# A decoder kernel of two layers: waits moved to their uses, result loads put between tile loads, GpSimd's deviations and dispatches reordered

## Chip, cores and metric

One NeuronCore of a Trainium2 chip runs the whole program as one launch. The metric is device time in microseconds, the median of several executions. Instructions are written for five engines that run side by side and meet only on semaphores: TensorE (PE in the profile, its weight loads PEld), VectorE (DVE), ScalarE (ACT), GpSimd (POOL) and SyncE (SP, which issues transfers). GpSimd also issues indirect transfers, which gather or scatter rows by a list of row numbers.

## The reference, cut to what matters

The input x has 2 sequences of 1024 tokens with 256 features. Each of six blocks adds its result to x and normalizes the sum (subtract the mean, divide by the deviation).

```python
x = _layernorm(x + _L0_attn_ref(x, ...))     # causal self-attention, 16 heads
x = _layernorm(x + _L0_xattn_ref(x, ctx, ...))
x = _layernorm(x + _L0_ffn_ref(x, ...))      # mixture: 8 experts, 2 for a token, and a shared one
x = _layernorm(x + _L1_attn_ref(x, ...))     # recurrence: state = decay * state + K, gated by R
x = _layernorm(x + _L1_xattn_ref(x, ctx, ...))
x = _layernorm(x + _L1_ffn_ref(x, ...))      # mixture: 16 experts, 4 for a token, and 2 shared ones
```

In the last mixture a token's scores are sigmoid(x @ w_gate.T); 2 of 4 groups of experts are allowed, the best 4 experts are taken, and their results are weighted and added to the shared experts' result.

## The kernel before

The tokens lie in 16 tiles of 128 rows. The stages follow each other, each in a block of its own, and a block ends with a barrier of all engines: self-attention, the first cross-attention, the first mixture (`moe0_stage`), the recurrence together with the second cross-attention (`recurrent_stage`), and the second mixture (`moe1_stage`). In front of some blocks a small one clears used semaphores (L68). Within a block each engine has its own written-out list of instructions and runs it in order; a wait holds up all that is behind it on that engine.

**First mixture (L1185).** TensorE first waits for the gate's weights and bias (L1701, semaphore `w_in`), turns eight tiles in two groups of four (L1608, `turn_four`), scores them (L1618), and goes on with the other two groups. VectorE chooses experts and lists which rows each expert gets; meanwhile TensorE does half of the shared expert. Then 39 items of 128 rows each are gathered, multiplied and stored by GpSimd: `keep_result` (L1339) scatters an item's result, `fetch` (L1334) gathers the rows of the one after the next three. After the last, GpSimd computes reciprocal deviations in six parts (`spread`, L1356) as VectorE delivers the variances.

**Recurrence and second cross-attention (L1798).** The order of the work is a plan (`recurrent_plan`, L1763), a list of steps that every engine walks through, doing the parts that are its own; a quarter is four tiles. At the head SyncE loads the columns (`cols`: scales, mixing factors, decay) and the weights `w`, both on the semaphore `w_in`, then seven small arrays on `x_in` (the context, its weights, biases, the mask). GpSimd writes the constants of the later routing (`route.constants`, L2281) and then turns VectorE's moments (step "st") into deviations and shifts (L1903 to L1906). ScalarE waits for `w_in` to reach 32 (L1940), computes decay and first (L1941, L1942), then normalizes four tiles (L1952). TensorE turns them (L2121), ScalarE evacuates (L1956), GpSimd takes differences of neighbouring tokens ("df", L1923), VectorE mixes (L2021, steps "mk", "mv", "mr"), TensorE multiplies ("k", "v", "r", L2146). Between them stands the context's product ("kt", L2126, which waits for all seven small arrays), its masks on GpSimd (L1926 to L1929) and on VectorE ("km", L2028). At the end VectorE chooses experts for the first half of the tokens and locates their places; "sx" steps are GpSimd's first dispatches: `route.scatter` (L2300) scatters the 128 rows of a tile to their places in the array `Xd1`, and a short memset that is waited for stands behind each. The plan's end reads:

```python
put(("dn", 3, 0), ("lc", 0, 0), ("sx", 0, 2))
put(("o", 3, 0), ("sx", 2, 3))
```

so scatters 0 and 1 come ahead of GpSimd's deviations for the first half of the last quarter (step "o" 3 0), and scatter 2 between these and the deviations of the second half ("o" 3 1). ScalarE's last normalizing (L1992) waits for the latter.

**Second mixture (L2401).** GpSimd scatters the other 29 of the 32 dispatches of the first half of the tokens, with five index lists written between them (L2531 to L2536, awaited by VectorE as `listed`, L2670), then the 32 of the second half: 13 alone, the rest between stores. SyncE waits for all 32 of the first half (L2503) and then loads 47 tiles of two items each (`load`, L2505), four deep: load q waits until TensorE has turned tile q - 4. TensorE's loop over q turns h of the pair before (L2879), multiplies up (L2868), turns the next tile (L2857), multiplies down (L2896); ScalarE evacuates into six result buffers (L2604), and GpSimd scatters each item's result into `Yd1a` or `Yd1b`, by halves of the tokens (`keep_result`, L2546). The first half ends in pair 23. In front of load 33 SyncE waits for all stores of the first half and issues all eight loads of their results (`fetch_results(0)`, L2514). VectorE weighs them into the tiles in pairs 30 to 45 (L2717), two instructions a pair, and measures each finished tile (L2724, L2725). GpSimd computes the deviation of the first four tiles behind the stores of pair 40, and VectorE scales them (`norm(0)`, L2731) at its own pair 40:

```python
if q == FROM + 10:     # FROM is 30; in GpSimd's loop and in VectorE's
    spread(0)          # norm(0) in VectorE's
```

After the loop come the shared experts for the second half (products L2626, `shared_product` 4 to 7), the second half's results, and five more deviations and scalings; `norm(1)` stands ahead of the products 4 and 5, and the deviations 1 to 5 follow each other on GpSimd.

Of the kernel before, what the change touches and what calls it, by code (L numbers as in the profile page):

```python
# [15 lines left out]
P = 128  # L16
# [1168 lines left out]
def moe0_stage(nc, a, G, W):  # L1185
# [105 lines left out]
    with nc.Block() as block:  # L1291
# [21 lines left out]
        def _(pool):  # L1313
# [33 lines left out]
            for u in range(N):  # L1347
                keep_result(u)
                if u + NX < N:
                    pool.wait_ge(xt_ready, u + 1)  # L1350
                    fetch(u + NX)

# [243 lines left out]
        def _(pe):  # L1596
# [104 lines left out]
            pe.wait_ge(w_in, 32)  # L1701
            turn_four(0)
            turn_four(1)
            score(0)
# [58 lines left out]
def recurrent_plan():  # L1763
# [22 lines left out]
    put(("o", 3, 0), ("sx", 2, 3))  # L1786
# [11 lines left out]
def recurrent_stage(nc, a, G, experts1, route):  # L1798
# [52 lines left out]
    w_in, x_in, set_up, consts = sem("w_in"), sem("x_in"), sem("set_up"), sem("consts")  # L1851
    row_ready = sem("row_ready")
# [30 lines left out]
    with nc.Block() as block:  # L1883

        @block.sync
        def _(sp):
            sp.dma_start(cols[:, :, :], a["rwkv_cols"]).then_inc(w_in, 16)
            sp.dma_start(w[:, :, :, :], a["rwkv_w"]).then_inc(w_in, 16)
            for to, name in ((wkT, "xk1"), (ctxT, "ctxT"), (wq, "xq1"), (ctx, "ctx")):
                sp.dma_start(to[:, :, :], a[name]).then_inc(x_in, 16)  # L1890
            sp.dma_start(bk[:, :], a["bk1"]).then_inc(x_in, 16)
            sp.dma_start(bq[:, :], a["bq1"]).then_inc(x_in, 16)
            sp.dma_start(m_i[:, :], a["mask1"].rearrange("b k -> (b k)").partition_broadcast(P)).then_inc(x_in, 16)
            experts1.prefetch(sp, a)

        @block.gpsimd
        def _(pool):
# [10 lines left out]
            route.constants(pool, ch)  # L1908
# [5 lines left out]
            for what, q, k in PLAN:  # L1914
# [10 lines left out]
                if what == "kt" and k == 0:  # L1925
                    pool.wait_ge(x_in, 16 * 7)  # L1926
                    ch.link(pool.tensor_copy(m_f[:, :], m_i[:, :]))
                    ch.link(pool.tensor_scalar(scale[:, :], m_f[:, :], float(D) ** -0.5, None, ALU.mult))
                    pool.tensor_scalar(hide[:, :], m_f[0:1, :], 0.0, -1e9, ALU.is_equal, ALU.mult).then_inc(set_up, 1)  # L1929
                    pool.wait_ge(set_up, 1)  # L1930
# [8 lines left out]
        def _(act):  # L1939
            act.wait_ge(w_in, 32)  # L1940
# [56 lines left out]
        def _(dve):  # L1997
# [10 lines left out]
            for what, q, k in PLAN:  # L2008
# [5 lines left out]
                if what in ("mk", "mv", "mr"):  # L2014
                    n = ("mk", "mv", "mr").index(what)
                    dve.wait_ge(w_in, 32)
# [96 lines left out]
        def _(pe):  # L2113
            for what, q, k in PLAN:
# [120 lines left out]
class Route1:  # L2235
# [4 lines left out]
    def __init__(self, nc, W):  # L2240
# [35 lines left out]
        self.where = sb("where", [P, HALVES, K * TH])  # L2276
        self.consts, self.hot_ready = sem("consts"), sem("hot_ready")
# [3 lines left out]
    def constants(self, pool, ch):  # L2281
# [14 lines left out]
        pool.iota(self.eye_e[:, :], pattern=[[1, E]], base=0, channel_multiplier=0, allow_small_or_imprecise_dtypes=True)  # L2296
        pool.iota(self.item[:, :], pattern=[[1, R]], base=0, channel_multiplier=0,
# [103 lines left out]
def moe1_stage(nc, a, G, W, route, out):  # L2401
# [10 lines left out]
    SCATTERS, SENT = TH * K, 3  # L2412
# [17 lines left out]
    lanes, order = flat_ga[:, AT:AT + P], flat_ga[:, AT + P:AT + P + M2]  # L2430
    AT += P + M2
    edges = flat_ga[:, AT:AT + HALVES * (R + 1)].rearrange("p (n b) -> p n b", n=HALVES)
    AT += HALVES * (R + 1)
    spare, own = flat_ga[:, AT:AT + R], flat_ga[:, AT + R:AT + R + 1]
    AT += R + 1
# [25 lines left out]
    listed, marked, turned_round, inv_ready = sem("listed"), sem("marked"), sem("turned_round"), sem("inv_ready")  # L2461
# [31 lines left out]
    with nc.Block() as block:  # L2493

        @block.sync
        def _(sp):
# [11 lines left out]
            def fetch_results(n):  # L2508
                results = Yd[n][1:T * K // HALVES + 1, :].rearrange("(r s p) c -> p r s c", r=K, p=P)
                wait_stored(sp, n, N - 1)  # L2510
                for s in range(TH):
                    if n:
                        sp.wait_ge(weighed, s + 1)
                    sp.dma_start(ga[:, s, :, :], results[:, :, s, :]).then_inc(gathered[s], 16)  # L2514
# [12 lines left out]
        def _(pool):  # L2527
            ch = Chain(pool, c_pool)
            pool.memset(half[:, :], -0.5)
            route.scatter(pool, ch, G, Xd, 0, SENT, SENT + 4, route.rest[:, :])  # L2530
            pool.iota(lanes, pattern=[[1, P]], base=0, channel_multiplier=0, allow_small_or_imprecise_dtypes=True)  # L2531
            pool.iota(order, pattern=[[1, M2]], base=0, channel_multiplier=0, allow_small_or_imprecise_dtypes=True)
            pool.iota(edges, pattern=[[P * R, HALVES], [P, R + 1]], base=0, channel_multiplier=0,
                      allow_small_or_imprecise_dtypes=True)
            pool.iota(spare, pattern=[[P, R]], base=P * M2 + 1, channel_multiplier=1, allow_small_or_imprecise_dtypes=True)
            pool.iota(own, pattern=[[1, 1]], base=1, channel_multiplier=1, allow_small_or_imprecise_dtypes=True  # L2536
                      ).then_inc(listed, 1)
            route.scatter(pool, ch, G, Xd, 0, SENT + 4, SCATTERS, route.rest[:, :])
# [24 lines left out]
            for q in range(N):  # L2563
# [3 lines left out]
                if q == FROM + 10:  # L2567
                    spread(0)
            for n in range(1, len(NORMS)):
# [46 lines left out]
        def _(dve):  # L2616
# [53 lines left out]
            dve.wait_ge(listed, 1)  # L2670
# [84 lines left out]
            norm(1)  # L2755
            shared_product(4)
            shared_product(5)
            shared_product(6)
# [355 lines left out]
```

## Time and profile before

| | us |
|---|---|
| median of 3 executions | 1433.16 |
| lowest and highest | 1427.81, 1433.29 |
| the profiled execution | 1432.78 |
| its span, first to last instruction | 1431.0 |
| TensorE busy | 1218.9 (85%) |
| VectorE busy | 734.5 (51%) |
| ScalarE busy | 527.8 (37%) |
| GpSimd busy | 489.5 (34%) |

The profile records one execution. Times of rows are microseconds from the span's start. What lies around the span is 1.78 us. TensorE is busy for 85% of the span, so most stages are set by it; where it stands still, another engine or a transfer sets the end. The mean granted clock of TensorE is 0.916 of its full speed.

### The profile page before, as it was taken

How to read it: one execution, taken by the hardware profiler on the slowest of the kernel's cores; microseconds unless marked ns; L12 is line 12 of the kernel's file. 1: busy time of each engine (PE TensorE's matmuls, PEld its weight loads, DVE VectorE, ACT ScalarE, POOL GpSimd, SP SyncE). 2: the span in 40 equal slices, each digit the busy share in tenths (PEclk: the TensorE clock that was granted, in tenths of full speed). 3: DMA queues.
4: the chain of work that ended last, by engine and by line, in shares of the span. 5: the costliest groups of instructions: out<-in, count | busy, mean ns of one | idle time of the engine just before them, and what ended most of it. 6: DMA issues, size and time to landing. Idle time of an engine off the chain costs nothing. (4 is left out here: it accounts for less than half of the span.)

```text
span 1431.0 us, 22627 instructions
## 1 busy us (share of the span) xinstructions
PE 1218.9 (85%) x6707; PEld 801.1 (56%) x6748; DVE 734.5 (51%) x1958; ACT 527.8 (37%) x995; POOL 489.5 (34%) x989
## 2 busy tenths in 40 slices
PE   6689898998868869999999999993988568988793
PEld 3244444444445468766767676882556436876662
DVE  4667676667165426122222222484776585534557
ACT  1267676776656513122222222322343101222220
POOL 6333333221433320122222222112331488876641
PEclk9589999999989959999999999996998588999997
DMA  3970000000000054101010101305000025557423
GB/s 132 332 270 2 1 0 1 0 0 1 1 1 1 1 216 182 35 32 35 30 38 30 38 30 34 129 1 223 31 0 1 30 88 177 162 163 251 132 98 123
DMA packets 61512, 109.23 MB, mean 76 GB/s; under 512 B 7329, under 2 KB 48802, under 8 KB 58466
## 3 DMA queue, kind: packets, MB, share of 16 engines
q1 hardware_dynamic: 50082, 77.03, 15.6%
q0 software_dynamic: 11328, 30.95, 6.1%
q8 instruction: 51, 0.84, 0.2%
q14 instruction: 51, 0.42, 0.1%
HBM read 65.61 MB, written 42.34 MB: 75 GB/s over the span
## 5 line engine op out<-in xcount | busy, mean ns | idle before, releaser
L1389 ACT ACTIVATE f_work<-f_bank,f_ub 128x128 f32<-128x128 f32 x312 | 84.8, 382 | 241.6 <-DVE f_work L1515 221.9
L494 ACT ACTIVATE att_PT<-att_ST 128x1024 f32<-128x1024 f32 (+1 forms) x192 | 147.8, 809 | 64.0 <-PE att_ST L608 32.5
L527 DVE CUSTOM_DVE_ANT_0 att_junk<-att_RB,att_causal_q 128x128 f32<-128x128 f32 (+3 forms) x256 | 120.9, 487 | 58.4 <-PE att_RB L590 46.3
L1697 PE MATMUL f_bank<-wd_down,f_work 128*128 x624 | 141.2, 380 | 0.5 <-ACT f_work L1389 0.5
L1677 PE MATMUL f_bank<-wu_up,f_work 128*128 x312 | 140.5, 593 | 0.7 <-DVE f_work L1501 0.7
L590 PE MATMUL att_RB<-att_kT,att_qT 96*128 96x512 bf16 (+3 forms) x384 | 121.0, 354 | 23.2 <-DVE att_mx L527 7.2
L1697 PEld LDWEIGHTS f_bank<-wd_down,f_work 128*128 128x128 f32 x624 | 115.6, 190 | 14.7 <-issue 0.7
L1339 POOL DMA_INDIRECT Yd<-f_work,f_inv x39 | 38.5, 987 | 236.6 <-DVE f_work L1515 236.6
L1507 DVE COPY f_work<-f_bank 128x512 f32<-128x512 f32 x78 | 54.0, 692 | 120.2 <-PE f_bank L1677 120.2
L2868 PE MATMUL f_bank<-w_w,f_xT 128*128 x376 | 98.3, 407 | 6.3 <-DVE f_xT L2692 3.6
L590 PEld LDWEIGHTS att_RB<-att_kT,att_qT 96*128 96x128 bf16 x384 | 33.8, 98 | 115.6 <-issue 38.6
L531 DVE TENSOR_REDUCE att_mx<-att_RB 128x1 f32<-128x512 f32 x128 | 88.0, 688 | 17.2 <-PE att_RB L590 16.5
L605 PE MATMUL att_ST<-att_qT,att_kT 128*128 128x512 bf16 (+3 forms) x353 | 93.5, 324 | 2.7 <-ACT att_PT L494 1.5
L1677 PEld LDWEIGHTS f_bank<-wu_up,f_work 128*128 128x128 f32 x312 | 56.3, 190 | 56.8 <-issue 56.8
L2868 PEld LDWEIGHTS f_bank<-w_w,f_xT 128*128 128x128 f32 x376 | 71.0, 199 | 25.4 <-issue 17.0
L2306 POOL DMA_INDIRECT Xd<-g_x,r_pos x64 | 70.3, 1098 | 37.0 <-DVE r_pos L2372 19.1
L620 PE MATMUL att_OT<-att_PT,att_vst 128*32 128x512 f32 (+3 forms) x768 | 82.5, 501 | 0.0
L427 POOL TENSOR_SCALAR att_negm<-att_rowmax 128x8 f32<-128x8 f32 x32 | 7.9, 246 | 197.0 <-DVE att_rowmax L535 197.0
L1515 DVE TENSOR_TENSOR f_work<-f_bank,f_db 128x256 f32<-128x256 f32 x39 | 16.6, 425 | 109.7 <-PE f_bank L1697 109.7
L1334 POOL DMA_INDIRECT f_work<-Xd,f_inv x39 | 38.0, 976 | 85.3 <-PE f_bank L1655 73.7
L2546 POOL DMA_INDIRECT Yd1b<-f_yo,f_inv x47 | 46.5, 989 | 39.7 <-ACT f_yo L2604 28.9
L2594 ACT ACTIVATE f_g<-f_bank 128x256 f32<-128x256 f32 x47 | 18.0, 383 | 113.4 <-PE f_bank L2868 113.4
(480 smaller groups left out, 2382.6 us busy)
## 6 DMA issues: line engine op xcount, KB each, us to landing
Xd<-g_zero SPq DMA_DIRECT2D x1, 12032.0 KB, 38.2
f_xin<-Xd SPq DMA_DIRECT2D x47, 256.0 KB, 2.9
wu_up<-up_w SPq DMA_DIRECT2D x9, 1024.0 KB, 14.2
wd_down<-down_w SPq DMA_DIRECT2D x9, 1024.0 KB, 18.2
w_w<-w SPq DMA_DIRECT2D x6, 768.0 KB, 10.0
wu_up<-Yd SPq DMA_DIRECT2D x16, 256.0 KB, 6.0
f_ga<-Yd1a SPq DMA_DIRECT2D x8, 512.0 KB, 9.7
f_ga<-Yd1b SPq DMA_DIRECT2D x8, 512.0 KB, 7.5
```

Of the source, the lines that this page charges most:

```text
L494: act.activation(buf[:, :, 0:w], ST[:, 2 * (k % 2):2 * (k % 2) + 2, 0:w], ACT.Exp, scale=float(HD) ** -0.5).then_inc(exp_done, 1)
L527: dve.tensor_tensor_reduce(junk[:, k % RING, 0:w], RB[:, bank, 0:w], G.causal_q[:, 512 - w:512], 1.0, LOWEST, ALU.add, ALU.max, to).then_i ...
L531: dve.tensor_reduce(to, RB[:, bank, :], AX_X, ALU.max).then_inc(bank_free[bank], 1)
L590: pe.matmul(RB[:, bank, 0:w], qT[1 - p][0:MROW, r, t * P:(t + 1) * P], kT[1 - p][0:MROW, 512 * c:512 * c + w], start=True, stop=True).then ...
L605: mm = pe.matmul(to[:, 0:512 - off], kT[p][:, kt * P:(kt + 1) * P], qT[p][:, r, 512 * c + off:512 * c + 512], start=True, stop=not diag)
L620: mm = pe.matmul(OT[32 * r:32 * r + 32, off:512], vst[p][:, kt, :], PT[k % 4][:, h, 0:512 - off], start=(kt == 0), stop=(kt == 4 * c + 3))
L1389: last = act.activation(hT[:, m, :], bank[:, TB_ + m // 4, (m % 4) * P:(m % 4 + 1) * P], ACT.Gelu, bias=ub[:, ds(e, 1), m])
L1507: dve.tensor_copy(h[:, 512 * n:512 * n + 512], bank[:, UB + n, :]).then_inc(up_done, 1)
L1677: mm = pe.matmul(bank[:, UB + n, :], xT[:, u % 2, kk, :], W.up[:, ds(e, 1), kk, 512 * n:512 * n + 512].rearrange("p o c -> p (o c)"), star ...
L1697: mm = pe.matmul(bank[:, YB + u % 2, 0:D], hT[:, m, :], W.down[:, ds(e, 1), m, :].rearrange("p o c -> p (o c)"), start=(m == 0), stop=(m = ...
L2306: pool.indirect_dma_start(Xd[:, :], bass.IndirectOffsetOnAxis(self.pos[:, n, r, s:s + 1], 0), G.x_sb[:, self.W.TH * n + s, :], None).then_ ...
L2868: mm = pe.matmul(bank[:, UB + p, 2 * F * i:2 * F * (i + 1)], xT[:, p, i, kk, :], w13[:, ds(e, 1), kk, :].rearrange("p o f -> p (o f)"), st ...
```

## The change

Eight edits are made, none to what is computed.

- First mixture: GpSimd drains its pipeline behind the last store. TensorE waits for the gate's weights behind the first two groups of transposes, ahead of the first scores.
- Recurrence: the columns have a semaphore of their own, `cols_in`. ScalarE and VectorE wait for it; TensorE's products wait for the weights alone. The routing's constants go from the head of GpSimd's list to the step "kt" 0, and take in the five index lists, which get tiles of their own.
- The dispatch: the step ("sx", 2, 3) is gone, so the second mixture scatters 30 of 32 and starts with number 2, with no lists between and no `listed`.
- Second mixture: one result load of the first half stands behind each of the tile loads 31 to 38. The first deviation stands behind the stores of pair 36. GpSimd drains its pipeline behind the second deviation. VectorE's `norm(1)` stands behind the products 4 and 5.

```diff
@@ moe0_stage
                     fetch(u + NX)
+            pool.drain()
...
-            pe.wait_ge(w_in, 32)
             turn_four(0)
             turn_four(1)
+            pe.wait_ge(w_in, 32)
             score(0)
@@ recurrent_plan
     put(("dn", 3, 0), ("lc", 0, 0), ("sx", 0, 2))
-    put(("o", 3, 0), ("sx", 2, 3))
@@ recurrent_stage
+    cols_in = sem("cols_in")
...
-            sp.dma_start(cols[:, :, :], a["rwkv_cols"]).then_inc(w_in, 16)
+            sp.dma_start(cols[:, :, :], a["rwkv_cols"]).then_inc(cols_in, 16)
...
-            route.constants(pool, ch)
             ch.done(pool.memset(half[:, :], -0.5))
...
                 if what == "kt" and k == 0:
+                    route.constants(pool, ch)
                     pool.wait_ge(x_in, 16 * 7)
...
-            act.wait_ge(w_in, 32)
+            act.wait_ge(cols_in, 16)
...
-                    dve.wait_ge(w_in, 32)
+                    dve.wait_ge(cols_in, 16)
...
-                        pe.wait_ge(w_in, 32)
+                        pe.wait_ge(w_in, 16)
@@ Route1.constants
+        pool.iota(self.lanes[:, :], pattern=[[1, P]], ...)
+        pool.iota(self.order[:, :], pattern=[[1, self.W.K * TH]], ...)
+        pool.iota(self.edges[:, :, :], pattern=[[P * R, self.W.HALVES], [P, R + 1]], ...)
+        pool.iota(self.spare[:, :], pattern=[[P, R]], base=P * self.W.K * TH + 1, channel_multiplier=1, ...)
+        pool.iota(self.own[:, :], pattern=[[1, 1]], base=1, channel_multiplier=1, ...)
@@ moe1_stage
-    SCATTERS, SENT = TH * K, 3
+    SCATTERS, SENT = TH * K, 2
...
             for q in range(N):
-                if q == FROM - 1 + NX:
-                    fetch_results(0)
                 load(q)
-            fetch_results(1)
+                if 0 <= q - FROM - 1 < TH:
+                    fetch_result(0, q - FROM - 1)
+            for s in range(TH):
+                fetch_result(1, s)
...
-            route.scatter(pool, ch, G, Xd, 0, SENT, SENT + 4, route.rest[:, :])
-            pool.iota(lanes, ...)
...
-            pool.iota(own, ...).then_inc(listed, 1)
-            route.scatter(pool, ch, G, Xd, 0, SENT + 4, SCATTERS, route.rest[:, :])
+            route.scatter(pool, ch, G, Xd, 0, SENT, SCATTERS, route.rest[:, :])
...
-                if q == FROM + 10:
+                if q == FROM + 6:
                     spread(0)
-            for n in range(1, len(NORMS)):
+            spread(1)
+            pool.drain()
+            for n in range(2, len(NORMS)):
                 spread(n)
...
-            dve.wait_ge(listed, 1)
...
-            norm(1)
             shared_product(4)
             shared_product(5)
+            norm(1)
             shared_product(6)
```

`fetch_result(n, s)` is `fetch_results(n)` for one s: for s 0 it first waits for all stores of half n, for the second half also until VectorE has weighed tile s of the first.

## Rows read from the trace of the kernel before

**Rows 1.** Waits over the whole span: waiting line, releaser, total us, times, longest us

```profile
POOL f_rstd L1356 <- DVE f_mv L1544: 50.4, 6, 15.0
...
PE f_bank L2857 <- DMA f_xin<-Xd: 18.0, 2, 12.9
...
DVE f_acc L2731 <- POOL f_rstd L2554: 16.1, 3, 8.4
```

**Rows 2.** The chain that ended last, its first piece of work: start, us, what

```profile
1390.46 3.70 PE f_bank L2825 x8
```

**Rows 3.** Timeline, head of the first mixture: start, us, engine, line, what, idle before

```profile
513.68 0.10 POOL L1315 MEMSET f_half<- 128x4 f32 x1 [2.05 <-POOLq L68]
...
516.69 3.68 PE L1608 MATMUL f_bank<-g_ident_f,g_x 128*128 128x128 f32 x16 [12.90 <-DMA f_gb<-gate_b]
```

**Rows 4.** Timeline, head of the recurrent stage

```profile
979.38 0.35 SPq L1887 DMA_DIRECT2D rx_cols<-rwkv_cols  x1
...
983.00 0.25 POOL L1906 TENSOR_SCALAR rx_shift<-rx_shift 128x4 f32<-128x4 f32 x1
...
983.60 0.43 SPq L1893 DMA_DIRECT2D rx_m_i<-mask  x1
...
985.04 0.20 ACT L1941 ACTIVATE rx_decay<-rx_cols 128x2 f32<-128x2 f32 x1 [4.37 <-DMA rx_w<-rwkv_w]
...
986.66 2.06 ACT L1952 ACTIVATE rx_xn<-g_x,rx_shift,rx_rstd 128x256 f32<-128x256 f32 x4
...
989.89 1.91 PE L2126 MATMUL rx_R<-rx_ctxT,rx_wkT 128*128 128x128 f32 x8
...
993.05 4.13 DVE L2021 SCALAR_TENSOR_TENSOR rx_xm<-rx_diff,rx_cols,rx_xt 128x512 f32<-128x512 f32 x6 [10.38 <-POOL rx_diff L1923]
```

**Rows 5.** Transfers: what, queue, KB each, median us from issue to landing

```profile
rx_m_i<-mask SPq DMA_DIRECT2D x1, 64.0 KB, 4.8
...
rx_cols<-rwkv_cols SPq DMA_DIRECT2D x1, 7.0 KB, 1.6
```

**Rows 6.** Timeline, end of the recurrent stage and dispatch in the second mixture

```profile
1128.74 1.07 POOL L2306 DMA_INDIRECT Xd<-g_x,r_pos  x1 [0.46 <-issue]
...
1130.04 0.23 POOL L1903 TENSOR_SCALAR rx_rstd<-rx_mv 128x2 f32<-128x2 f32 x1
...
1139.08 0.96 POOL L2306 DMA_INDIRECT Xd<-g_x,r_pos  x1 [0.28 <-POOL r_rest L112]
...
1141.03 1.76 DVE L2639 TENSOR_TENSOR f_ga<-r_where,f_ga 128x1536 f32<-128x1536 f32 x1 [0.51 <-POOL f_ga L2536]
1141.17 2.48 POOL L2306 DMA_INDIRECT Xd<-g_x,r_pos  x1 [0.17 <-issue]
...
1180.83 17.10 SPq L2505 DMA_DIRECT2D f_xin<-Xd  x8
```

**Rows 7.** Timeline, expert loop of the second mixture, pairs 30 to 43

```profile
1296.02 9.22 SPq L2514 DMA_DIRECT2D f_ga<-Yd1a  x8
...
1307.68 0.38 PE L2879 MATMUL f_bank<-g_ident_f,f_h 128*128 128x128 f32 x2
...
1322.88 0.38 PE L2879 MATMUL f_bank<-g_ident_f,f_h 128*128 128x128 f32 x2
...
1339.80 0.18 DVE L2725 BATCH_NORM_AGGREGATE f_mv<-f_st 128x2 f32<-128x6 f32 x1
...
1340.44 0.96 POOL L2546 DMA_INDIRECT Yd1b<-f_yo,f_inv  x1 [0.28 <-POOL r_rest L112]
...
1348.38 0.38 PE L2879 MATMUL f_bank<-g_ident_f,f_h 128*128 128x128 f32 x2
...
1358.54 1.38 DVE L2731 TENSOR_SCALAR f_acc<-f_acc,f_mv,f_rstd 128x256 f32<-128x256 f32 x4 [8.40 <-POOL f_rstd L2554]
...
1369.67 0.38 PE L2879 MATMUL f_bank<-g_ident_f,f_h 128*128 128x128 f32 x2
```

**Rows 8.** Timeline, behind the expert loop

```profile
1390.46 3.70 PE L2825 MATMUL f_bank<-r_xTf,w_w 128*128 128x512 f32 x8 [1.02 <-DVE f_hs L2626]
```

More of the change, by code:

```diff
@@ L2276, in __init__ @@
         self.where = sb("where", [P, HALVES, K * TH])
+        self.lanes, self.order = sb("lanes", [P, P]), sb("order", [P, K * TH])
+        self.edges = sb("edges", [P, HALVES, R + 1])
+        self.spare, self.own = sb("spare", [P, R]), sb("own", [P, 1])
         self.consts, self.hot_ready = sem("consts"), sem("hot_ready")
@@ L2296, in constants @@
         pool.iota(self.eye_e[:, :], pattern=[[1, E]], base=0, channel_multiplier=0, allow_small_or_imprecise_dtypes=True)
+        rough = dict(allow_small_or_imprecise_dtypes=True)
+        pool.iota(self.lanes[:, :], pattern=[[1, P]], base=0, channel_multiplier=0, **rough)
+        pool.iota(self.order[:, :], pattern=[[1, self.W.K * TH]], base=0, channel_multiplier=0, **rough)
+        pool.iota(self.edges[:, :, :], pattern=[[P * R, self.W.HALVES], [P, R + 1]], base=0, channel_multiplier=0, **rough)
+        pool.iota(self.spare[:, :], pattern=[[P, R]], base=P * self.W.K * TH + 1, channel_multiplier=1, **rough)
+        pool.iota(self.own[:, :], pattern=[[1, 1]], base=1, channel_multiplier=1, **rough)
         pool.iota(self.item[:, :], pattern=[[1, R]], base=0, channel_multiplier=0,
@@ L2429, in moe1_stage @@
     AT += M2 * (R + 1)
[L2430 to L2435, printed above, removed]
+    lanes, order, edges = route.lanes[:, :], route.order[:, :], route.edges[:, :, :]
+    spare, own = route.spare[:, :], route.own[:, :]
     blk, lane = flat_ga[:, AT:AT + M2], flat_ga[:, AT + M2:AT + 2 * M2]
@@ L2460, in moe1_stage @@
     gathered = [sem(f"gathered{s}") for s in range(TH)]
-    listed, marked, turned_round, inv_ready = sem("listed"), sem("marked"), sem("turned_round"), sem("inv_ready")
+    marked, turned_round, inv_ready = sem("marked"), sem("turned_round"), sem("inv_ready")
     turned, copied = [sem(f"turned{k}") for k in range(KD)], [sem(f"copied{k}") for k in range(KD)]
@@ L2506, in load, with fetch_result @@
                              ).then_inc(x_in[n], 16)
-            def fetch_results(n):
+            def fetch_result(n, s):
                 results = Yd[n][1:T * K // HALVES + 1, :].rearrange("(r s p) c -> p r s c", r=K, p=P)
[L2510 to L2514, printed above, removed]
+                if s == 0:
+                    wait_stored(sp, n, N - 1)
+                if n:
+                    sp.wait_ge(weighed, s + 1)
+                sp.dma_start(ga[:, s, :, :], results[:, :, s, :]).then_inc(gathered[s], 16)
             for q in range(N):
-                if q == FROM - 1 + NX:
-                    fetch_results(0)
                 load(q)
-            fetch_results(1)
+                if 0 <= q - FROM - 1 < TH:
+                    fetch_result(0, q - FROM - 1)
+            for s in range(TH):
+                fetch_result(1, s)
             for n, (t0, t1) in enumerate(NORMS):
@@ L2529, in _ @@
             pool.memset(half[:, :], -0.5)
-            route.scatter(pool, ch, G, Xd, 0, SENT, SENT + 4, route.rest[:, :])
[L2531 to L2537, printed above, removed]
-            route.scatter(pool, ch, G, Xd, 0, SENT + 4, SCATTERS, route.rest[:, :])
+            route.scatter(pool, ch, G, Xd, 0, SENT, SCATTERS, route.rest[:, :])
             def keep_result(u):
```

## The prediction

> **What bounds the kernel now.** I read four views, from the whole to the instruction. The list of waits over the whole span names two that belong to no steady loop: VectorE's last scaling (L2731) waited three times for GpSimd's deviations, once for 8.4 us, and TensorE's turning of fetched rows (L2857) waited twice for its transfer, 12.9 and then 5.1 us [rows 1]. Next the chain that ended last: it starts on the shared products of the last stage at 1390.46 [rows 2], so what stands ahead of that instruction lengthens the run. Then the timeline at the places that the diff touches: the heads of the first mixture and of the recurrent stage [rows 3, 4], the dispatch between the recurrent stage and the second mixture [rows 6], its expert loop [rows 7] and its end [rows 8]. Last the transfers, for the time from issue to landing [rows 5]. The reader is to see one thing in each: TensorE stands still, and what it waits for was asked for too late, or not needed yet. The stages follow each other through barriers, and each stage's engines run on semaphores alone, so a time gained at a stage's head is carried to its end.
>
> **The change, part by part.** The sum is made against the profiled execution's own 1432.78 us, 0.4 under the median of the three runs, 1433.16 (they spread from 1427.81).
>
> *Gate weights.* TensorE starts its first transposes at 516.69, having waited for the gate bias, while GpSimd had begun the stage at 513.68 [rows 3]. The transposes need no gate. Started with the stage, the 16 of them (3.68) end near 517.4, and the wait, now ahead of the first scores, has been satisfied since 516.7: a gain of 516.69 - 513.72 = **3.0**. Behind it nothing but TensorE's own products stands until the experts begin. Bounds 2.0 and 3.0: the copies between transposes and scores could cost up to one.
>
> *Columns.* ScalarE waited 4.37 us for the weights although it reads only columns; its normalizing began at 986.66 [rows 4]. The columns land 1.6 after their issue at 979.38, at 981.0 [rows 4, 5]; with two small activations and one table load they're used by 982.8. The next gate is GpSimd's shift, ready at 983.25 [rows 4]: ScalarE gains 3.4. Next late is TensorE's context product (L2126), at 989.89: it needs all seven small loads, and the mask, issued at 983.60, lands 4.8 later, at 988.4 [rows 4, 5]. So it gains 1.4 only. The products behind it wait for ScalarE's evacuation, which gained 3.4. I take the middle, **2.4**, with 1.4 and 3.4 as ends. The constants now run on GpSimd behind the first differences, five iotas more than before; their cover is VectorE's six mixes of 4.13 us [rows 4], after which VectorE reads GpSimd's scale. If the cover is gone, the lower end holds. Moved off the head, they free GpSimd by nothing: it waits there for VectorE's moments.
>
> *Dispatch.* The third scatter leaves the gap between the two deviation chains. In it GpSimd spent 0.46 idle and then 1.30 until the second chain began [rows 6]: that chain, ScalarE's last normalizing and the barrier come 1.7 earlier. The scatter comes back as the first of 30 in the next stage, 1.3 to 1.4, its transfer issued some us later into an idle queue, where only the last of 32 is awaited. The iotas are gone from between the scatters: from 1139.08 to 1141.17 instead of 1.3 to 1.4, so 0.7 [rows 6]. SyncE loads the first tile when all 32 have landed, at 1180.83 [rows 6]: a gain of 1.7 - 1.35 + 0.7 = **1.05**. VectorE no longer waits 0.51 for the iotas; it isn't late there. One scatter took 2.48 beside VectorE's comparison of two SBUF tensors, against 0.96 for the one before [rows 6]; moved by a microsecond, one such meeting more or fewer is -1.5 or +1.5. The Trainium skill's "SBUF — State Buffer", Who interferes with whom, holds that GpSimd and VectorE share a port pair under an exclusive lock, which an operation with two SBUF inputs can hold against GpSimd; the scatter's 2.48 agrees. By that rule alone the dispatch would gain nothing sure, as the same comparisons still run beside it; by the rows it's 1.05.
>
> *Interleaved result loads.* SyncE issued eight result loads in 9.22 us from 1296.02, with the next tile's load behind them; TensorE then went from one turning of h at 1307.68 to the second after at 1322.88 [rows 7]. Undisturbed it takes (1348.38 - 1322.88) / 7 = 3.64 per pair of items [rows 7], so 15.20 - 7.29 = **7.9** were lost, the slow pair after the stop included. Now each pair brings one tile and one result load, and VectorE uses a result every two pairs, so the last of eight is ahead by six pairs. Behind SyncE's first wait, for the last store of the first half, stands the load of tile 32: it slips some 4 us, to about 1297, and is needed near 1306. Gain 0 to 7.9; I take all.
>
> *First deviation.* GpSimd computed it after the stores of pair 40, and those need TensorE's pair 41, which needs VectorE, which was waiting: 8.40 idle [rows 7]. From 1348.38 to 1369.67 TensorE made three pairs in 21.29 instead of 10.93 [rows 7]: 10.4 lost. Now it stands behind pair 36. VectorE's fourth measure ends at 1339.98, and GpSimd gets there at about 1341.4 [rows 7]: the wait is already met, and the store queued behind it slips by one to two us, with six result buffers in hand. The four scalings (1.38) stay on VectorE, mostly in its own idle time: 0.2 kept back, bounded by 1.4. Gain 9.0 to 10.4, taken **10.2**.
>
> *The end.* TensorE's 1.02 before 1390.46 [rows 8] came from scalings put ahead of the product it needed. With products 4 and 5 first, that is gone: **1.0**. The scalings then fall into VectorE's gap until product 6; results aren't needed sooner than product 7.
>
> *Drains.* No row shows one. The first sits where GpSimd then idled 15.0 us for VectorE [rows 1]; the second behind the second deviation, with only deviations 2 to 5 queued behind, for which VectorE weighs four tiles first. Even a drain that lasted until the last transfer landed would be covered: 0. A gain is excluded, since no transfer waits for GpSimd's next instruction there. The Trainium skill's "VectorE: DVE Perf Modes", The DRAIN you can't avoid, knows a boilerplate drain of about 12 ns on every engine; that would be nothing too, and no run here shows it.
>
> Sum: 3.0 + 2.4 + 1.05 + 7.9 + 10.2 + 1.0 = 25.5; 1432.78 - 25.5 = 1407.2, against the median 1407.6. I say **1407.5**.
>
> **The rivals.**
> *One loop stop stays* (0.13). The tile load behind the store's wait, or result transfers that take the queue when the stores are densest, could still starve TensorE once; or the first scaling could still come late. For it: the stop was a full queue, and the bytes are the same. Against: they now come over eight pairs. 1407.5 + 7.9 = 1415.4, or 1417.7 with the other.
> *Small gains taken back* (0.06). The scatters and moved constants each meet VectorE's two-input operations, at 1.5 a meeting [rows 6], and the columns gain their lower end: about 1412. This is what the lock of the Trainium skill's "SBUF — State Buffer", Who interferes with whom, would make of it.
> *It doesn't do what it says* (0.03). Both loop stops only move to the next late thing (a full transfer queue, a full GpSimd): 1407.5 + 18.1 = 1425.6.
> *Slower* (0.03). Each tile load now has a result load in front of it. If each then came later than TensorE's lead of four pairs less a turning, 14 us, tiles 32 to 39 would each stop it by 7.9. Four such stops give 1439, within the noise; from five on it's slower, 1447, and eight give 1471. Against: with eight ahead, the load came 9.22 late and was then slow, and stopped TensorE once.
>
> **How the numbers follow.** The forecast has 0.75. Its own bounds: up from the lower ends (1.0 gates, 1.0 columns, 1.5 meetings, 1.2 scaling) 1412, down (columns 1.0, meetings 1.5, and runs that spread over 5.5 downwards) 1402. One stop that stays gives 1415.4, taken in: 1402 to 1416 leaves out its other kind, the last two rivals and the tails, under 2 in 10. A measurement of this kernel can tell about 0.5%, 7.2 us, from no change: below 1426.0 is faster. Forecast, stop and small losses lie there, and half of the third rival: 0.95 with a little for what I don't see, so 0.94; same 0.03, slower 0.03.
>
> **What would show it.** First transposes of the first mixture with the stage's start, no wait for the gate; ScalarE's normalizing in the recurrent stage right behind GpSimd's shift, not 3.4 after it; two scatters ahead of the last deviations and none between; first tile load 1 us sooner after the stage before; result loads singly between tile loads, with pairs of 3.6 throughout and the granted clock at full from there to the end of the loop; first scaling with no wait; product 4 ahead of the second scaling. I'm wrong if TensorE stops again between pairs 30 and 41, if a gain at a stage's head is gone by its end, or if GpSimd is seen standing in a drain while someone waits.

## The result, and the profile after

The changed kernel took 1409.54 us (median of 8 runs, 1405.33 to 1411.05), the kernel before 1433.22 (8 runs, 1427.44 to 1436.02): a ratio of 0.984, 95% interval 0.982 to 0.9861. The profiled execution took 1407.61 us with a span of 1404.8 and a granted clock of 0.920, against 1432.78, 1431.0 and 0.916. So 25.17 us went between the two profiles; the prediction's sum was 25.5. Its forecast was 1407.5, 2.0 below the median.

The waits over the whole span come first, as [rows 1] did. VectorE's wait for the first deviation is gone from the list, and TensorE's wait for a fetched tile is down from 18.0 us in two stops to the one at the loop's start:

```profile
POOL f_rstd L1357 <- DVE f_mv L1545: 50.4, 6, 14.2
...
POOL f_rstd L2552 <- DVE f_mv L2725: 30.5, 4, 18.6
...
PE f_bank L2857 <- DMA f_xin<-Xd: 11.2, 1, 11.2
```

The timeline of the changed kernel at the places that the prediction named follows: head of the first mixture (answers to [rows 3]), end of that mixture and head of the recurrent block [rows 4], dispatch [rows 6], expert loop [rows 7] and its end [rows 8].

```profile
513.76 0.10 POOL L1315 MEMSET f_half<- 128x4 f32 x1 [2.05 <-POOLq L68]
...
513.80 3.65 PE L1609 MATMUL f_bank<-g_ident_f,g_x 128*128 128x128 f32 x16 [9.93 <-PEq L68]
...
971.24 0.74 DVE L1551 TENSOR_SCALAR g_x<-wu_up,f_mv,f_rstd 128x256 f32<-128x256 f32 x2 [0.61 <-POOL f_rstd L1358]
...
972.48 0.10 POOL L1909 MEMSET rx_half<- 128x4 f32 x1 [1.28 <-POOLq L1291]
972.52 1.40 DVE L2003 BATCH_NORM_STATS2 rx_st<-g_x 128x6 f32<-128x256 f32 x4 [0.54 <-PEq L1291]
...
974.19 0.20 ACT L1942 ACTIVATE rx_decay<-rx_cols 128x2 f32<-128x2 f32 x1 [0.42 <-DMA rx_cols<-rwkv_cols]
...
976.38 2.07 ACT L1953 ACTIVATE rx_xn<-g_x,rx_shift,rx_rstd 128x256 f32<-128x256 f32 x4 [0.48 <-POOL rx_shift L1907]
...
981.40 2.08 PE L2127 MATMUL rx_R<-rx_ctxT,rx_wkT 128*128 128x128 f32 x8 [1.56 <-DMA rx_m_i<-mask]
...
990.63 1.22 DVE L2041 TENSOR_TENSOR_SCAN rx_state<-rx_decay,rx_R 128x512 f32<-128x512 f32 x1 [2.13 <-PE rx_R L2147]
...
1128.01 0.10 POOL L2536 MEMSET f_half<- 128x4 f32 x1 [2.40 <-POOLq L68]
...
1134.51 2.64 POOL L2316 DMA_INDIRECT Xd<-g_x,r_pos  x1 [0.28 <-POOL r_rest L112]
1134.56 1.74 DVE L2640 TENSOR_TENSOR f_ga<-r_where,r_edges 128x1536 f32<-128x1536 f32 x1
...
1291.06 0.55 SPq L2511 DMA_DIRECT2D f_xin<-Xd  x1
1291.66 0.46 SPq L2520 DMA_DIRECT2D f_ga<-Yd1a  x1
...
1329.41 0.24 POOL L2552 TENSOR_SCALAR f_rstd<-f_mv 128x4 f32<-128x4 f32 x1
...
1337.97 1.54 DVE L2731 TENSOR_SCALAR f_acc<-f_acc,f_mv,f_rstd 128x256 f32<-128x256 f32 x4
...
1360.06 10.46 PE L2825 MATMUL f_bank<-r_xTf,w_w 128*128 128x512 f32 x24
...
1370.36 3.62 PE L2836 MATMUL f_bank<-w_w,f_hs 128*128 128x256 f32 x16
```

The reader sees nearly all that the prediction said would be seen. Transposes start with the stage. ScalarE's normalizing has 0.48 us left to wait, for GpSimd's shift. TensorE's context product waits for the mask, the load named as next late. Result loads alternate with tile loads. The first scaling has no wait, and the 24 products of the end run without a break. In the list of transfers a result load now takes 5.5 us from issue to landing, before 9.7.

One row was not forecast: the 0.54 us in front of VectorE's first instruction of the recurrent block. In the kernel before, the same place reads:

```profile
972.71 0.74 DVE L1550 TENSOR_SCALAR g_x<-wu_up,f_mv,f_rstd 128x256 f32<-128x256 f32 x2 [0.61 <-POOL f_rstd L1357]
...
979.38 0.11 POOL L2285 MEMSET r_low<- 128x16 bf16 x1 [6.71 <-POOLq L1291]
...
979.42 1.41 DVE L2002 BATCH_NORM_STATS2 rx_st<-g_x 128x6 f32<-128x256 f32 x4 [5.97 <-PEq L1291]
```

All engines had ended at 973.45, and nothing ran for 5.97 us. The table follows the gain from place to place, by one instruction in both traces ("earlier" is the time before less the time after):

| instruction | before | after | earlier | since the last row |
|---|---|---|---|---|
| first transposes, first mixture | 516.69 | 513.80 | 2.89 | +2.9 |
| routing's count (bf16 product) | 545.23 | 543.75 | 1.48 | -1.4 |
| VectorE's last scaling there | 972.71 | 971.24 | 1.47 | 0.0 |
| VectorE's first, recurrent block | 979.42 | 972.52 | 6.90 | +5.4 |
| second quarter's transposes | 1000.26 | 992.08 | 8.18 | +1.3 |
| first dispatch scatter | 1123.91 | 1119.55 | 4.36 | -3.8 |
| second mixture begins | 1134.08 | 1128.01 | 6.07 | +1.7 |
| first tile load | 1180.83 | 1175.80 | 5.03 | -1.0 |
| turning of h, near pair 21 | 1267.96 | 1263.67 | 4.29 | -0.7 |
| turning of h behind the loads | 1322.88 | 1310.67 | 12.21 | +7.9 |
| turning of h behind the scaling | 1369.67 | 1347.33 | 22.34 | +10.1 |
| shared product behind the loop | 1393.99 | 1370.36 | 23.63 | +1.3 |
| end of the span | 1431.0 | 1404.8 | 26.2 | +2.6 |

Around the span lie 2.81 us in this profiled execution and 1.78 before, which takes 1.03 off: 25.17. Three large steps of the table stand in no term of the prediction: +5.4 and +2.6 at the ends of two blocks, and -3.8 inside the recurrent block. A fourth, -0.7 in the first half of the expert loop, is small beside what that stretch varies by (below).

### The profile page after: what moved, and what is told of

The parts are those of the page before. It is cut to its first block and busy times, and to the rows that moved or that the text cites. A ratio compares the mean times of both kernels' runs of the same rounds, so it can differ in the third digit from the quotient of the medians.

```text
span 1404.8 us, 22626 instructions
## 1 busy us (share of the span) xinstructions
PE 1223.3 (87%) x6707; PEld 803.1 (57%) x6748; DVE 734.1 (52%) x1958; ACT 528.5 (38%) x995; POOL 491.7 (35%) x989
## 5 line engine op out<-in xcount | busy, mean ns | idle before, releaser
L2868 PE MATMUL f_bank<-w_w,f_xT 128*128 x376 | 95.2, 397 | 7.1 <-DVE f_xT L2692 4.3
L1645 PE MATMUL f_bank<-f_xTf,wu_up 128*128 128x256 f32 x256 | 59.3, 393 | 0.0
L2700 DVE TENSOR_TENSOR f_h<-f_g,f_bank 128x256 f32<-128x256 f32 x47 | 19.8, 421 | 71.0 <-ACT f_g L2595 66.7
## 6 DMA issues: line engine op xcount, KB each, us to landing
w_w<-w SPq DMA_DIRECT2D x6, 768.0 KB, 10.1
```

The costliest lines, as they stand in the source:

```text
L1645: mm = pe.matmul(bank[:, m % 4, 0:C], W.up[:, SH, kk, P * m:P * (m + 1)], xTf[:, kk, at:at + C], start=(kk == 0), stop=(kk == KD - 1))
L2868: mm = pe.matmul(bank[:, UB + p, 2 * F * i:2 * F * (i + 1)], xT[:, p, i, kk, :], w13[:, ds(e, 1), kk, :].rearrange("p o f -> p (o f)"), st ...
```

## The experiments

Each edit is made to the changed kernel, except the ninth. Times without a span are medians. Beside the three groups of experiments (1 to 4, 5 to 8, 9 to 12) the kernel before took 1433.5, 1434.78 and 1434.33, beside the result 1433.22, so one or two us more or less than the changed kernel's 1409.54 mean little; the traces place what the medians can't tell.

**The first drain away**, and moved ahead of 4 and of 34 of the 78 indirect transfers of the first mixture (39 gathers, 39 scatters).

```diff
                 if u + NX < N:
                     pool.wait_ge(xt_ready, u + 1)
                     fetch(u + NX)
+                if u == 34:          # second kernel; 19 in the third
+                    pool.drain()
-            pool.drain()             # first kernel: this alone
```

> The changed kernel without the drain behind the first mixture's last store; all else as changed. Theory (the end of a block waits for GpSimd to drain, and that takes about 5.4 us where many indirect transfers have gone before; put behind the last store it is hidden in GpSimd's idle 14 us): the gap from the end of VectorE's last scaling to its first instruction of the recurrent block goes from 0.5 us back to about 6.0, that block starts about 5.4 later (977.9 where the changed kernel has 972.5), and the time is 1410 to 1415 against 1409.5, because the recurrent block gives between nothing and 4 us back through the granted clock. Rival (the drain is worth nothing, as the prediction held; the short gap comes from the constants that left the head of GpSimd's list): the gap stays at 0.5 and the block starts at 972.5. On the recurrent block itself, from its first instruction to the first of the second mixture, 155.5 us in the changed kernel and 154.7 before: if the clock's low stretches fall by the hour and not by the code, it differs here by over 1 us with the same code; if the moved constants or the column wait lost the 3.8 us inside it, it stays within 0.3 of 155.5.

> The changed kernel with the first drain four stores earlier: behind item 34 of 0 to 38, so that 4 scatters and no gather follow it. If the drain at a block's end costs by the transfers issued since the last one (5.4 us for 78), the gap at the end of the first mixture is 0.5 + 0.3 = 0.8 us. If it costs the same once any transfer has been issued, about 6.0. Inside the loop GpSimd stands still for the drain, with two result buffers between: TensorE may lose 0 to 5 us there.

> The changed kernel with the first drain in the middle of the items, behind item 19: 19 scatters and 15 gathers follow it, 34 of 78 transfers. If the drain at the block's end costs by the transfers since the last one, the gap is 0.5 + 5.4 x 34 / 78 = 2.9 us; if it costs the same once any has been issued, 6.0. TensorE may lose 0 to 6 us in the loop.

VectorE's first instruction of the recurrent block, one fence for each kernel in that order; the idle time before it stands in brackets:

```profile
978.07 1.41 DVE L2002 BATCH_NORM_STATS2 rx_st<-g_x 128x6 f32<-128x256 f32 x4 [5.97 <-PEq L1291]
```

```profile
973.83 1.41 DVE L2004 BATCH_NORM_STATS2 rx_st<-g_x 128x6 f32<-128x256 f32 x4 [0.54 <-PEq L1291]
```

```profile
973.31 1.40 DVE L2004 BATCH_NORM_STATS2 rx_st<-g_x 128x6 f32<-128x256 f32 x4 [2.37 <-PEq L1291]
```

Without the drain the gap is 5.97 again, so it was the drain that shortened it, not the moved constants. With 4 transfers behind the drain the gap is 0.54, with 34 it is 2.37, with all 78 5.97: it grows with the transfers issued since the last drain, (5.97 - 2.37) / 44 = 0.08 us each. That 34 give 1.8 and not 34 x 0.08 = 2.8 fits GpSimd's having ended 0.8 us ahead of VectorE. That the block's end itself drains GpSimd is argued from these gaps; the trace lists no such instruction. All these transfers had long landed: without the drain the last was issued at 911.70, no scatter there took over 6.7 us to land, and the gap begins at 972.10. Inside the loop a drain cost TensorE nothing that shows: from the mixture's start to the end of VectorE's last scaling it is 458.2 us with the drain behind the loop, behind item 34 and behind item 19.

But the time moved far less than 5.4: 1411.15 (5 runs) without the drain, 1.6 above the changed kernel, which these medians don't tell apart; one run each gave 1409.97 and 1406.86 for the others. The windows view shows where it went, over the recurrent block from its first instruction to the second mixture's first (columns: stretch, length, busy time and instructions of PE, PEld, DVE, ACT, POOL, granted clock, DMA share, GB/s). The changed kernel:

```profile
972.52:1128.01 155.49, 121.08 (x444) 78.93 (x444) 99.84 (x276) 51.18 (x81) 45.05 (x111) 0.77 0.16 60
```

Without the first drain:

```profile
978.07:1129.29 151.22, 116.63 (x444) 77.26 (x444) 99.83 (x276) 51.41 (x81) 45.06 (x111) 0.80 0.16 62
```

The same instructions take 4.3 us longer behind the short gap, all of it TensorE at a granted clock of 0.77 instead of 0.80 (its busy time is 4.45 us more).

**The second drain away.**

```diff
             spread(1)
-            pool.drain()
```

> The changed kernel without the drain behind the second deviation of the second mixture. Theory (the end of the last block drains GpSimd, which takes longer than the last store's landing): from the end of VectorE's last scaling to the end of the span 5.1 us, as before, where the changed kernel has 2.6; with what lies around the span the time grows by about 1.5, to 1411. Rival (worth nothing): 2.6, and 1409.5.

VectorE's last scaling ended at 1400.82 and the span at 1406.0: 5.2 us, against 2.6 in the changed kernel (1402.22 to 1404.8). The gain at the end is the drain's. It doesn't show in the time: 1408.38 (4 runs), as the recurrent block of this kernel was 152.9 us long by itself and 2.0 us lie around the span of its profiled run, 2.8 around the other.

**The gate's wait back ahead of the transposes.**

```diff
+            pe.wait_ge(w_in, 32)
             turn_four(0)
             turn_four(1)
-            pe.wait_ge(w_in, 32)
```

> The changed kernel with TensorE's wait for the gate's weights ahead of its transposes again. Both theories: the first transposes start at about 516.7, 2.9 later than in the changed kernel. Prediction's theory: all that follows shifts by 2.9 too, so the routing's count (the first bf16 product with the upper triangle, 543.75 in the changed kernel) comes at 546.7. Rival (the granted clock rises from its half at about 539 wherever TensorE began, so the work ahead of it ran at half clock and only half of the gain was kept): 545.2, as before, a shift of 1.5. The clock's rise itself lay between 538.3 and 541.4 in five runs with the early start, so up to 1.5 either way is not told apart by one run.

```profile
517.84 3.67 PE L1609 MATMUL f_bank<-g_ident_f,g_x 128*128 128x128 f32 x16 [13.11 <-DMA f_gb<-gate_b]
...
547.97 0.22 PE L1627 MATMUL f_bank<-f_hot,f_upper 128*128 128x128 bf16 x1
```

The stage began at 514.62 here, so the transposes came 3.2 late and the count 33.35 us behind the stage's start. The changed kernel and the ten others that start early have 29.6 to 30.0; the kernel before had 31.55, and again, in the ninth experiment, 32.99. The rival (the clock rises at a set hour, so only half of the gain is kept) has two of the three late starts against it: they cost 1.5, 3.1 and 3.4, two of them about the 3.0 of the term, and the small one is that of the profile on which the prediction rested. The loss lasts to the mixture's end: up to the end of VectorE's last scaling it is 1.6, 3.0 and 3.4. The one run took 1411.31.

**The result loads together, and the deviation late.**

```diff
             for q in range(N):
+                if q == FROM - 1 + NX:
+                    for s in range(TH):
+                        fetch_result(0, s)
                 load(q)
-                if 0 <= q - FROM - 1 < TH:
-                    fetch_result(0, q - FROM - 1)
...
-                if q == FROM + 6:        # the other kernel: this alone
+                if q == FROM + 10:
                     spread(0)
```

> The changed kernel with the eight result loads of the first half issued together in front of tile load 33 again; all else as changed. Theory (the stop belongs to the burst in front of the tile load): TensorE stops once near pair 31 and loses 7.9 us there, 1417.4 against 1409.5, and the first deviation stays without a wait. Rival (the two stops are one lateness: without the late deviation the burst's stop is made up by a later wait): under 4 us, 1413 or less.

> The changed kernel with the first deviation behind the stores of pair 40 again; all else as changed. Theory (VectorE waits for GpSimd, which waits for stores whose products wait for VectorE): the first scaling waits 8.4 us, TensorE loses 10.1 near pair 41, and the time is 1419.6. Rival (part of the late deviation came from the loads' stop before it): the wait is under 5 us, 1415 or less.

The loads together took 1415.14 (4 runs), 5.6 more, between the two expectations. TensorE stopped once, for a tile:

```profile
1302.11 15.52 SPq L2511 DMA_DIRECT2D f_xin<-Xd  x6
...
1311.47 0.66 PE L2858 MATMUL f_bank<-g_ident_f,f_xin 128*128 128x128 f32 x4 [3.35 <-DMA f_xin<-Xd]
```

Two pairs took 12.35 us instead of 7.29, so 5.1 were lost, not 7.9. The burst went out 2.36 us after the tile load ahead of it, in the kernel before 3.45 [rows 7]: the stores that SyncE waits for were less late. In the ninth experiment, whose loads are still the old ones, the burst went out 0.61 behind the tile load and the two pairs took 11.12, so 3.8 were lost. The burst is the cause; its price was 3.8, 5.1 and 7.9 in three traces, and it went up with the wait for the stores (0.61, 2.36, 3.45).

The late deviation took 1419.61 (4 runs), 10.1 more, as expected:

```profile
1339.13 0.38 PE L2879 MATMUL f_bank<-g_ident_f,f_h 128*128 128x128 f32 x2
...
1349.21 1.38 DVE L2731 TENSOR_SCALAR f_acc<-f_acc,f_mv,f_rstd 128x256 f32<-128x256 f32 x4 [8.33 <-POOL f_rstd L2553]
...
1350.98 0.69 PE L2879 MATMUL f_bank<-g_ident_f,f_h 128*128 128x128 f32 x2 [8.08 <-DVE f_h L2700]
...
1360.20 0.38 PE L2879 MATMUL f_bank<-g_ident_f,f_h 128*128 128x128 f32 x2
```

The wait of 8.33 us is there without any burst before it, so the two stops were two.

**ScalarE waits for the weights again.**

```diff
             act.wait_ge(cols_in, 16)
+            act.wait_ge(w_in, 16)
```

> The changed kernel with ScalarE waiting at the recurrent block's head for the weights as well as the columns; the constants stay moved. Counted from the block's first instruction: ScalarE's first normalizing goes from 3.9 us back to about 7.3. Theory (the mask's load, which TensorE's context product waits for, is the next late thing): that product stays within 0.5 of 8.9 and the first evacuation that it needs comes no later, so at most 1.6 us are lost where VectorE's first scan runs (18.15 in the changed kernel, 19.43 before). Rival (the prediction's middle, 2.4): the scan comes at 20.5. The block's whole length isn't used: with the same code it was 151.2 to 155.6 us in five runs, by where the clock was low.

The normalizing came 8.48 us after the block's start, later than the 7.24 of the kernel before, because with two waits the table's load, too, stood behind the second:

```profile
980.14 1.28 ACT L1943 ACT_TABLE_LOAD   x1 [25.43 <-DMA rx_w<-rwkv_w]
...
983.04 2.06 ACT L1954 ACTIVATE rx_xn<-g_x,rx_shift,rx_rstd 128x256 f32<-128x256 f32 x4
```

The context product came at 11.72, not near 8.9, and the scan 20.52 us after the start, the rival's 20.5. Neither theory is borne out, as the edit cost 1.24 us more than what it was to undo; less these the scan would be at 19.3. The one run took 1409.78. Kernels with the same gap ahead of the block answer better. Without the first drain (gap 5.97) the scan came at 19.39 in the kernel before and at 17.11 and 17.05 in the two changed ones (the first experiment and the tenth): 2.3. With it (gap 0.54) it came at 19.34 in the ninth experiment and at 17.98 to 18.28 in seven changed kernels: about 1.2.

**The kernel before with the two drains alone.**

```diff
                     fetch(u + NX)
+            pool.drain()
...
-            for n in range(1, len(NORMS)):
+            spread(1)
+            pool.drain()
+            for n in range(2, len(NORMS)):
                 spread(n)
```

> The kernel before with nothing but the two drains. Both theories: the gap at the end of the first mixture falls from 6.0 to 0.5 us, and from VectorE's last scaling to the end of the span 2.6 us instead of 5.1. Theory 1 (the clock takes most of the first drain's gain back: the recurrent block is shorter when a longer gap stands before it, 151.2 us behind the gap of 6.0 against a median of 155.4 in seven runs behind 0.5, with the same code): the recurrent block grows from 154.7 to about 158, and the time is 1428 to 1431 against 1433.4. Theory 2 (the drains are worth all that the gaps show, and the block's length is chance): the block stays between 151.5 and 158, and the median is 1426 to 1427. Also a second look at the gate: TensorE starts 3.0 behind the stage here, and the routing's count comes 31.5 (as once before) or 33.4 us (as with the late wait put back) behind it, against 29.7 to 30.0 in eight runs with the early start.

The gap, and the recurrent block:

```profile
976.71 1.41 DVE L2003 BATCH_NORM_STATS2 rx_st<-g_x 128x6 f32<-128x256 f32 x4 [0.54 <-PEq L1291]
```

```profile
976.71:1131.88 155.17, 116.21 (x444) 77.29 (x444) 99.70 (x276) 51.06 (x81) 45.20 (x108) 0.80 0.16 61
```

It took 1427.96 (9 runs) against 1434.33 (14 runs of the kernel before on the same chip), a ratio of 0.9953, interval 0.9932 to 0.9973. The drains alone are worth 6.4 us, between 3.9 and 9.8; the median lies between the two forecasts. The gaps were as both theories had them (0.54, and 2.6 at the end). The recurrent block was 155.17 us long, against 154.66: it did not grow to 158, so the first theory was too simple. In the kernel before the short gap cost the block 0.5 us, in the changed kernel more (below).

**No first drain again, with the second scaling first; the drain behind item 19 again, timed.**

```diff
+                if u == 19:              # the second kernel alone
+                    pool.drain()
-            pool.drain()                 # both kernels
...
+            norm(1)                      # the first kernel alone
             shared_product(4)
             shared_product(5)
-            norm(1)
```

> The changed kernel without the first drain, and with VectorE's second scaling (norm 1) ahead of the products 4 and 5 again; the two places are 380 us apart and are read apart. First drain, theory 1 (the clock takes the gain back): gap 6.0, recurrent block 150.8 to 152 us, and the time is 1411 to 1412 with the 1.3 below in it. Theory 2: block anywhere from 151 to 156, time 1413 to 1416. Second scaling: TensorE's third group of shared products waits 1.0 us for it again, and from the last turning of h to product 6's group 1.3 us more than in the changed kernel, as the prediction's 1.0; rival (the wait moves to the products behind, where VectorE is late anyway): under 0.3.

> The changed kernel with the first drain behind item 19, once more and timed (1406.86 in its one run). Theory 1 (the recurrent block is shorter behind a longer gap): gap 2.4, block 151 to 152 us again, time 1407 to 1409, not above the changed kernel's 1409.5. Theory 2 (block's length is chance): the gap costs 1.8, time 1411, block 152 to 156.

The recurrent block of the first, and of the second:

```profile
977.38:1128.65 151.27, 116.89 (x444) 77.34 (x444) 99.81 (x276) 51.33 (x81) 45.20 (x111) 0.80 0.16 62
```

```profile
975.48:1126.92 151.44, 116.89 (x444) 77.33 (x444) 99.83 (x276) 51.40 (x81) 45.20 (x111) 0.80 0.16 62
```

Behind a gap of 2.4 or 6.0 us the block of the changed kernel took 151.2 to 151.5 in all four profiles. Behind 0.54 it took 155.4 to 155.7 in four and 152.7 and 152.9 in two. So the clock takes back 1.5 to 4.4 of the 5.4 us: not chance alone, and not always the same. The times don't speak against it: 1412.44 without the drain, of which 1.3 are the scaling's (below), so 1.6 for the drain, as in the first experiment. With the drain behind item 19 1408.49 (5 runs), a ratio to before of 0.9825, interval 0.9804 to 0.9846, not told apart from the changed kernel. No version here beats it by what a measurement can tell. Why the clock is lower behind the short gap stays open.

The scaling ahead of the products brings TensorE's stop back, and with it 1.3 us:

```profile
1361.76 7.03 PE L2824 MATMUL f_bank<-r_xTf,w_w 128*128 128x512 f32 x16
1369.83 3.70 PE L2824 MATMUL f_bank<-r_xTf,w_w 128*128 128x512 f32 x8 [1.03 <-DVE f_hs L2626]
...
1376.82 3.60 PE L2824 MATMUL f_bank<-r_xTf,w_w 128*128 128x512 f32 x8
```

From 1361.76 to 1376.82 it is 15.06 us, in the changed kernel 13.76 (1360.06 to 1373.82).

**The third scatter back between the deviations.**

```diff
-    SCATTERS, SENT = TH * K, 2
+    SCATTERS, SENT = TH * K, 3
...
     put(("dn", 3, 0), ("lc", 0, 0), ("sx", 0, 2))
+    put(("o", 3, 0), ("sx", 2, 3))
```

> The changed kernel with the third scatter between the two deviation chains again, so that 29 of 32 are left to the second mixture; the index lists stay moved. Theory (as predicted): the second mixture begins 1.7 us later behind the end of GpSimd's first deviation chain, its first tile load comes 1.3 to 1.4 sooner behind the mixture's start (46.4 where eight runs had 47.7 to 48.7), net 0.3 to 0.4 slower, not to be told in the time (1410). Rival (the scatter meets VectorE's comparison, 2.6 us instead of 1.0): the load comes only 0.1 us sooner, net 1.6 slower.

1409.83 (4 runs), no difference, as expected. From the start of GpSimd's first deviation chain to the mixture's start it took 7.42 us, against 5.71: 1.7. The first tile load came 46.69 after that start, in the changed kernel 47.79: 1.1 sooner. Net 0.6 for the change by these two traces. But that load came 47.72 to 48.73 behind the start in eleven traces of the changed dispatch, so the net is anything from -0.3 to 0.7. The kernel before had 46.75 with the five lists still between its scatters, and 47.71 in the ninth experiment; so whether taking these out gave 0.06 or 1.0 isn't told, and the term's 0.7 is neither shown nor refuted.

## Why the prediction came out as it did

The total was right, 25.5 against 25.17, but not term by term, and its closeness is luck: one step was wrong, three terms came out smaller in this pair of profiles, and these shortfalls, with what the clock and the loop took back, happened to be of the size of what the wrong step had left out.

*Drains: wrong.* "Even a drain that lasted until the last transfer landed would be covered: 0. A gain is excluded, since no transfer waits for GpSimd's next instruction there." The place was judged by what waits for a transfer; what waited was the end of the block, and with it all engines. The drains gave 5.4 and 2.6 us at two block ends, and alone 6.4 us of time. A row of before did show it: GpSimd's 6.71 us in front of the recurrent block, while the mixtures begin 2.05 and 2.4 after GpSimd's last work. The Trainium skill's "VectorE: DVE Perf Modes", The DRAIN you can't avoid, which the prediction set beside it, speaks of drains of about 12 ns; the ends of 2.37 and 5.97 us here aren't of that kind. The Trainium skill's "PSUM — Partial Sum Buffer", Engine vs sequencer instructions, says that a drain waits until its engine is fully idle. The trace agrees in so far as a drain in GpSimd's idle time took 5.4 us off the block's end; what a transfer that has landed still leaves to drain, no run here shows.

*What took it back* was the recurrent block, where 3.8 us were lost again between the first scan and the first dispatch scatter: the same 412 products at a granted clock of 0.83 in that stretch, before 0.86. That "a time gained at a stage's head is carried to its end" doesn't hold there, and a gain gone by its stage's end was one of the prediction's own signs of being wrong.

*Gate weights*, 3.0: 1.5 in this pair of profiles, 3.1 and 3.4 by two others. The size holds, and so does the step that carries it to the mixture's end; the chosen profile of before had a cheap late start.

*Columns*, 2.4 as a middle: 1.3 in this pair of profiles, but 2.3 between kernels without the first drain and about 1.2 between kernels with it. The term was made for a drain that changes nothing, and without one its size holds (one profile of the kernel before, two of the other). TensorE's first products gained 2.6 us, but behind the short gap they ran at half clock for longer (5.30 us for eight in the changed kernel, 4.12 and 4.35 in the two without the first drain, 3.98 before).

*Dispatch*, 1.05: 0.67 in this pair, of which the 1.7 between the deviation chains are sure and the rest varies by a microsecond from trace to trace. The slow scatter beside VectorE's comparison (2.48 [rows 6]) is still there with 2.64, so at this place there was one such meeting before and one after. That agrees with the lock of the Trainium skill's "SBUF — State Buffer", Who interferes with whom.

*Result loads*, 7.9: 7.9 between the two traces, 5.6 in time and 5.1 in the trace when put back alone, 3.8 in the ninth experiment. The cause holds, its size was that of one trace. *First deviation*, 10.2: 10.1 both ways. *The end*, 1.0: 1.3 both ways. In the loop's first half, at pairs 17 to 21, 1.1 us were lost; that wasn't tried, and the seven pairs around it took 29.8 to 32.5 us in twelve kernels with the change, 28.7 and 33.1 in two without, so it needn't be the change's.

## What to carry to other kernels

Look at the handover between two blocks as at any other wait: compare the idle time of all engines there with that of other handovers, and where GpSimd has issued many indirect transfers, give it a drain where it idles anyway. Sort the terms of a sum by how they can be lost again: a stop in the middle of a loop at full clock came back whole (7.9 and 10.1), a gain ahead of a stage whose clock rises and falls was partly taken back in most profiles. And a single profile of before prices a wait only as well as that one execution shows it: here 1.5, with 3.1 and 3.4 in two others, and 7.9 for a burst that cost 3.8 and 5.1 in two others.

## What the runs showed of the hardware that was not expected

At the first mixture's end all engines stood still for a time that grew by 0.08 us for each indirect transfer that GpSimd had issued since its last drain (0.54, 2.37 and 5.97 us behind 4, 34 and 78), though the last had landed long before; a drain behind the last of them, in its own idle time, took that away. The figure doesn't carry over to the second mixture: its 156 transfers would make 12.5 us, and its end took only 2.6 us longer without a drain (5.2 instead of 2.6, the last store's landing within it). What sets the price there stays open.

The same 444 matrix products of the recurrent block took 151.2 to 155.7 us with the changed kernel's code, at a mean granted clock of 0.80 and 0.77, and the length went with the idle time ahead of the block: the longer gap gave the shorter block in four of four. In the kernel before, one profile each, it was 154.66 behind the long gap and 155.17 behind the short, so what decides isn't the gap alone.
